# The last cross layer takes its turned context from device memory, stored there by the expert stage

## The edit

The expert stage stores `ct` of each batch to a new array in device memory, `context_turned` (16 x 128 x 1601). The copies into `ct` wait for the store of the batch before. The cross part of layer 3 leaves out `ctx` and `ldc` and has a new token `ldt` instead, which loads the turned context into `srct` in two halves once the last value product of the batch before has read it; `k` and `v` wait for that load.

```diff
+            at("ldt", 2, "ldt")                    # place 0.28 of a batch
...
+                if tok[0] in ("ctx", "ldc") and spec.ctx_t is not None or tok[0] == "ldt" and spec.ctx_t is None:
+                    continue
...
+                elif k == "ldt":
+                    if i:
+                        sp.wait_ge(a_full, a_done(("v", len(s.groups) - 1), s, i - 1))
+                    half = s.keys // 2
+                    sp.dma_start(s.srct[:, 0:half], spec.ctx_t[n][:, 0:half]).then_inc(s.c_in, 16)
+                    sp.dma_start(s.srct[:, half:s.keys], spec.ctx_t[n][:, half:s.keys]).then_inc(s.c_in, 16)
...
# TensorE, "k" and "v"
-                    pe.wait_ge(a_free, a_done(("ctx", tok[1]) if s.has_ctx else ("xt",), s, i))
+                    if spec.ctx_t is not None:
+                        pe.wait_ge(s.c_in, (i + 1) * 32)
+                    else:
+                        pe.wait_ge(a_free, a_done(("ctx", tok[1]) if s.has_ctx else ("xt",), s, i))
...
# expert stage, SyncE
+            def store_c(n):
+                if n < nb:
+                    for g in range(len(TG)):
+                        sp.wait_ge(*moved("c", (g,), n))
+                    sp.dma_start(ctx_t_d[n], ct[:]).then_inc(ct_out, 16)
...
+            store_c(0)
+            store_c(1)
             for n in range(nb):
                 load_c(n + 3)
+                store_c(n + 2)
                 store(n)
...
+            sp.wait_ge(ct_out, 16 * nb)
...
# expert stage, VectorE and ScalarE, "c"
                     wait(dve, s_full, n * QT * NCH)
+                    wait(dve, ct_out, 16 * n)
...
                     wait(act, s_full, n * QT * NCH)
+                    wait(act, ct_out, 16 * n)
...
+    ctx_t = scratch("context_turned", (B, D, S))
```

More of the change, by code:

```diff
@@ L100, in __init__ @@
     def __init__(self, name, keys, x_src, x_dst, wq, wk, wv, wo, bq, bk, bv, bo, eps, ctx=None, ctx_ln=None,
-                 q_cols=None, k_cols=None, gate=None, mlp=None, after=None):
+                 q_cols=None, k_cols=None, gate=None, mlp=None, after=None, ctx_t=None):
         self.name, self.keys, self.x_src, self.x_dst = name, keys, x_src, x_dst
@@ L107, in __init__ @@
         self.ctx_ln = ctx_ln
+        self.ctx_t = ctx_t
         self.q_cols = q_cols
@@ L1248, in expert_stages, with expert_layer @@
     return out
-def expert_layer(nc, w, x_src, x_dst, ctx_d, cols_d, rows_d, ident_d, nb):
+def expert_layer(nc, w, x_src, x_dst, ctx_d, ctx_t_d, cols_d, rows_d, ident_d, nb):
     KEYS, KT = S, -(-S // P)
@@ L1326, in expert_layer @@
         ln_st, ln_p, x_ln = sem("ln_stats"), sem("ln_small"), sem("x_ln")
+        ct_out = sem("context_out")
         u_full, u_free = sem("ring_full"), [sem(f"ring_free{i}") for i in range(RING_U)]
@@ L1787, in own, with cross @@
                          q_cols=(first_col, first_col + 1), gate=gate, after=after)
-    def cross(prefix, name, x_src, x_dst, q, q_b, kv, kv_b, wo, bo, eps, ctx_ln, q_cols, k_cols, mlp, after=None):
+    def cross(prefix, name, x_src, x_dst, q, q_b, kv, kv_b, wo, bo, eps, ctx_ln, q_cols, k_cols, mlp, after=None, ctx_t=None):
         w, b = a[prefix + kv], a[prefix + kv_b]
@@ L1792, in cross @@
                          a[prefix + q_b], part(b, 0), part(b, 1), a[prefix + bo], eps, ctx=a["ctx_1024"],
-                         ctx_ln=ctx_ln, q_cols=q_cols, k_cols=k_cols, mlp=mlp, after=after)
+                         ctx_ln=ctx_ln, q_cols=q_cols, k_cols=k_cols, mlp=mlp, after=after, ctx_t=ctx_t)
     def batches(spec):
@@ L1804, in layers @@
     expert_layer(nc, {**w1, "wq": a["L1_xcond_Wq"], "wk": a["L1_xcond_Wk"], "wv": a["L1_xcond_Wv"],
-                      "gamma": a["L1_xcond_ln_gamma"], "beta": a["L1_xcond_ln_beta"]}, xs[1], xs[2], a["ctx_1024"], cols, rows, ident, B)
+                      "gamma": a["L1_xcond_ln_gamma"], "beta": a["L1_xcond_ln_beta"]}, xs[1], xs[2], a["ctx_1024"], ctx_t, cols, rows, ident, B)
     l2_cross = cross(p2, "l2_cross", xs[2], xs[3], "Wq", "bq", "Wkv", "bkv", "Wp", "bp", 1e-5, 1e-5,
@@ L1810, in layers @@
                      dict(w1=a[p3 + "fc1_w"], b1=a[p3 + "fc1_b"], w2=a[p3 + "fc2_w"], b2=a[p3 + "fc2_b"],
-                          cols=(L3_COLS + 2, L3_COLS + 3), gate=3, eps=1e-6), after=("z", 0))
+                          cols=(L3_COLS + 2, L3_COLS + 3), gate=3, eps=1e-6), after=("z", 0), ctx_t=ctx_t)
     attention_phase(nc, "pb", [Stream("c", S, batches(l2_cross) + batches(l3_cross), 0), Stream("z", NQ, batches(l3_self), -4)], cols, rows, ident, False, {}, PLACES_LAYERS23)
```

## The program it belongs to

```python
# layer 0, cross part: the context is normalised first
kv_c = _ln(context) @ W_kvc + b_kvc
# layer 1, experts: plain context, one head
k = prototype_bank @ Wk
scores = jnp.einsum('bth,bph->btp', q, k) * H ** (-0.5)
# layer 2: normalised and modulated context
xkv = _ada_ln(x_kv, t_vec, Wss_kv, bss_kv)
kv = (xkv @ Wkv + bkv).reshape(B, Lkv, 2, nh, dh)
# layer 3, cross part: plain context, 16 heads of 8
kv = (context @ kv_w + kv_b).reshape(B, S, 2, H, HD)
attn = jnp.einsum('bhnd,bhsd->bhns', q, k) * SCALE
```

## Where the time went without the edit

| what | before |
| --- | --- |
| median of 3 runs | 5283.68 us (5279.14 to 5287.49) |
| profiled execution, span | 5282.2 us |
| PE busy | 4674.1 us, 88% |
| DVE busy | 4160.5 us, 79% |
| ACT busy | 3597.9 us, 68% |
| POOL busy | 1667.0 us, 32% |
| data moved by DMA, mean rate | 271.12 MB, 51 GB/s |

### One profiled run, no edit

One profiled execution on the slowest core, in us unless ns is written; L12 is line 12 of the kernel. 1 busy time (PEld: TensorE's weight loads), 2 busy tenths in 40 slices (PEclk: granted clock), 3 DMA queues, 4 the chain that ended last, 5 costly groups with the idle time before them and its releaser, 6 DMA issues.

```text
span 5282.2 us, 123295 instructions
## 1 busy us (share of the span) xinstructions
PE 4674.1 (88%) x47956; PEld 2177.8 (41%) x47956; DVE 4160.5 (79%) x8997; ACT 3597.9 (68%) x4899; POOL 1667.0 (32%) x2339
## 2 busy tenths in 40 slices
PE   3799999999999588866999999999999999999997
PEld 1244444444443377752333333333333443333333
DVE  4598888888888244445999999999888888888884
ACT  1377777777777344432777777777787777777776
POOL 3443443443341100014233333242323233223321
PEclk9699999999999799986999999999999999999998
DMA  2221211211210111111121212121121211111110
GB/s 51 61 65 49 67 54 49 68 52 50 65 38 29 46 34 34 29 30 58 45 61 53 69 52 69 54 63 55 55 70 52 64 44 58 50 54 57 43 48 8
DMA packets 362976, 271.12 MB, mean 51 GB/s; under 512 B 47911, under 2 KB 325002, under 8 KB 362396
## 3 DMA queue, kind: packets, MB, share of 16 engines
q1 hardware_dynamic: 362396, 263.23, 17.3%
HBM read 86.96 MB, written 12.78 MB: 19 GB/s over the span
## 4 chain that ended last, share of the span: by engine, by line
PE 38%; DVE 7%; ACT 5%; issue 4%; POOL 0%; SPq 0%; DMA 0%; ACTq 0%; POOLq 0%; DVEq 0%
PE pb_obank L1027 14%; PE pb_dbank L1040 9%; PE pb_aunit L1003 6%; DVE pb_c_maxs L699 5%; ACT pb_probs L778 4%; PE pb_aunit L1081 2%; PE pb_aunit L1074 1%; PE pb_aunit L1066 1%; PE pb_dbank L1088 1%; PE pb_aunit L1114 1%; PE pb_aunit L1108 1%; PE pb_aunit L1011 1%; PE pb_aunit L1098 1%; DVE pb_c_mbf L709 1%; PE pb_aunit L1048 0%
## 5 line engine op out<-in xcount | busy, mean ns | idle before, releaser
L699 DVE TENSOR_REDUCE pb_c_maxs<-pb_dbank 128x1 f32<-128x512 f32 (+1 forms) x3584 | 2045.5, 627 | 312.2 <-PE pb_dbank L1040 293.4
L778 ACT ACTIVATE pb_probs<-pb_aunit 128x1024 f32<-128x1024 f32 (+1 forms) x1792 | 1761.6, 1024 | 276.2 <-PE pb_aunit L1003 223.8
L699 DVE TENSOR_REDUCE pa_c_maxs<-pa_dbank 128x1 f32<-128x512 f32 (+1 forms) x1792 | 1028.3, 627 | 181.5 <-PE pa_dbank L1040 167.6
L778 ACT ACTIVATE pa_probs<-pa_aunit 128x1024 f32<-128x1024 f32 (+1 forms) x960 | 937.4, 1024 | 194.9 <-PE pa_aunit L1003 160.6
L1027 PE MATMUL pb_obank<-pb_probs,pb_c_vaug 128*9 128x256 f32 x13312 | 945.6, 381 | 2.8 <-ACT pb_probs L778 0.2
L1040 PE MATMUL pb_dbank<-pb_c_kst,pb_c_qst 62*128 62x512 bf16 (+1 forms) x4096 | 760.6, 341 | 104.6 <-DVE pb_c_maxs L699 87.5
L1003 PE MATMUL pb_aunit<-pb_c_qst,pb_c_kst 64*128 64x256 bf16 x6144 | 581.2, 272 | 64.2 <-ACT pb_probs L778 40.6
L1040 PEld LDWEIGHTS pb_dbank<-pb_c_kst,pb_c_qst 62*128 62x128 bf16 x4096 | 227.7, 93 | 649.0 <-DVE pb_c_maxs L699 466.3
L1027 PE MATMUL pa_obank<-pa_probs,pa_c_vaug 128*9 128x256 f32 x6656 | 467.0, 381 | 1.3 <-ACT pa_probs L778 0.8
L1040 PE MATMUL pa_dbank<-pa_c_kst,pa_c_qst 62*128 62x512 bf16 (+1 forms) x2048 | 405.1, 348 | 44.9 <-DVE pa_c_maxs L699 21.1
L1027 PEld LDWEIGHTS pb_obank<-pb_probs,pb_c_vaug 128*9 128x9 f32 x13312 | 243.1, 89 | 372.3 <-issue 207.0
(11 more groups left out here) (475 smaller groups left out, 6737.6 us busy)
## 6 DMA issues: line engine op xcount, KB each, us to landing
pb_c_kst<-pb_c_ksp SPq DMA_DIRECT2D x384, 200.1 KB
pa_c_kst<-pa_c_ksp SPq DMA_DIRECT2D x192, 200.1 KB
pb_c_cin<-in_ctx SPq DMA_DIRECT2D x32, 768.0 KB
pa_c_cin<-in_ctx SPq DMA_DIRECT2D x16, 768.0 KB
moe_cin<-in_ctx SPq DMA_DIRECT2D x16, 768.0 KB
pb_c_qst<-pb_c_qsp SPq DMA_DIRECT2D x384, 32.0 KB
pa_z_qst<-pa_z_qsp SPq DMA_DIRECT2D x192, 32.0 KB
pa_z_kst<-pa_z_ksp SPq DMA_DIRECT2D x192, 32.0 KB
```

The costliest lines, as they stand in the source:

```text
L699: dve.tensor_reduce(dst, dbank[N % RING_D][:, 0:cnt * width].rearrange("p (s c) -> p s c", s=cnt), AX.X, ALU.max).then_inc(d_free, 1)
L778: act.activation(probs[u % RING_P][0:rows].rearrange("p a i q -> p (a i q)"), src[0:rows, :], ACT.Exp, scale=HD ** -0.5).then_inc(a_free, 1)
```

## Expected

The prediction took TensorE, 92% busy in the last cross layer, as the limit: 26.7 us freed, a little lost to waits, the store counted zero, so 5283.7 - 24.5 = 5259.2 us. Predicted 5259 us, range 5246 to 5275.

## Timing with the edit

The kernel needs nearly the same time, 0.19% less.

The kernel with the change takes 5274.8 us (median of 19 runs, 5271.8 to 5279.92) against 5285.35 us of the kernel before (19 runs): 0.9981 of the time, 95% interval 0.9974 to 0.9988. That is 10.55 us where 24.5 were forecast.

A forecast was written before the change was run, and what follows sets the result against it.

The forecast's parts named there:

- The change takes 1.67 us of TensorE out of each of 16 batches, 26.7 us in all: Last cross layer: removing the context's transposes, pieces of 1.02 and 0.65 us per batch, frees 26.7 us of TensorE.
- A little of that will turn into waits; 24.5 us remain: Last cross layer: TensorE idles some 8% because VectorE and ScalarE hold buffers, so 24.5 of 26.7 us are gained.
- The store in the expert stage costs nothing: Expert stage: the 820 KB store per batch has about 26 us, needs 16 at 51 GB/s, so counts zero.
- The load of the turned context delays nothing; at the worst it delays the stacked keys by 2.5 us a batch: Last cross layer: same bytes, half a batch early, so no wait; at worst, queued behind key-stacking copies, it delays keys 2.5 us.
- this rival: Last cross layer: load delays keys 2.5 us in 16 batches, losing 16 x 0.9 us, 5298 us; chance of slower 0.08.
- All 16 batches gain alike: Last cross layer: the same 1.67 us of TensorE was counted for each of the 16 batches.

## Afterwards

### Why the prediction missed the size of the gain

The forecast was 24.5 us of gain; 10.55 us were measured. The main cause: the change gave back most of its gain through the order of the work that it brought along. A steady batch is one of the last cross layer behind the end of the self-attention, timed from one store of the output to the next. Taking the context's transposes out shortens it by 1.32 us (81.98 to 80.66) when the row maxima stay where they were. But the program places the maxima by a small model of the engines, in which the transposes took TensorE time and were places to put a maximum; without them twelve maxima per batch come one or two units of scores or values later, and that costs 1.22 us of the 1.32 (81.88). The kernel before with this new order and nothing else changed has batches of 83.28 us instead of 81.98, and is 0.31% slower as a whole (ratio 1.0031, 1.0019 to 1.0043). The change with the old order of the maxima took 0.9969 (0.9957 to 0.9982) of the time of before, against 0.9981 (0.9974 to 0.9988) as made.

The measured 5274.80 us still lies just inside the stated range, whose upper end was 5275. That is luck: the range had no term for the order of the work.

Point by point:

- *The change takes 1.67 us of TensorE out of each of 16 batches, 26.7 us in all.* The size was right. With the old order and with VectorE's maxima cut to half the columns, a batch is 1.60 us shorter with the change than without it (79.12 against 80.72). TensorE's busy time itself fell by less with the change as made, 1.29 us per steady batch; the matmuls of the row maxima overlap less there and cover more time (145.0 to 149.8 us in seven batches).
- *A little of that will turn into waits; 24.5 us remain.* This is the step that failed. It took TensorE's 92% share of busy time for a limit that hands nearly every freed microsecond on, and it did not ask what happens to the order of the work, though the diff removes tokens from the list that the order is worked out from. In seven steady batches TensorE was busy 9.0 us less, and the batches were 0.8 us shorter; its waits grew from 33.9 to 43.0 us, mostly scores that waited for ScalarE to empty one of two PSUM units (9.5 to 16.9 us). The longest of them, 0.84 us, stands once per batch, where two score units now follow each other with only a short maximum behind them. With the change in the old order the waits for ScalarE are 8.9 us.
- *What is left of the 1.67 us in the old order, 0.35 us*, is owed to VectorE. At half the columns all but 0.07 us of the 1.67 comes through. The matmuls of the row maxima, as many and as long in both kernels, cover 145.0 us of seven batches before and 148.2 with the change in the old order; at half the columns 136.1 and 136.8. So this wait is hidden in TensorE's busy time, and its busy share of 92% holds some waiting.
- *The order itself* costs 0.54 us a batch at half the columns (79.66 against 79.12) instead of 1.22. So it hurts through more than ScalarE alone: a VectorE that is busy 492.9 of 573.1 us has a part in it. By which waits this part arises was not separated.
- *The store in the expert stage costs nothing.* It held. 800.5 KB landed 3.5 us after issue; the copy that waits for it came 23 us later. The part of the trace from the first to the last scores of that stage was 507.5 us before and 508.4 after.
- *The load of the turned context delays nothing; at the worst it delays the stacked keys by 2.5 us a batch.* The feared delay did not come: no wait of TensorE for a transfer stands among the waits listed for the steady batches, and with the order put back and VectorE eased the batch lost its transposes but for 0.07 us. (The price of this rival was slightly off: 2.5 less 1.67 is 0.83 us a batch and not 0.9, which gives 5297 us.)
- *All 16 batches gain alike.* They did not. The first seven contexts of the layer are turned while the self-attention still runs beside it, from 3772 us on; there the change gained 7.47 us (640.65 to 633.18 us from the ninth to the last store of the self-attention's result), and the old order gained no more (633.38). Behind them, nine batches from the fourth to the thirteenth store of the output took 736.92 us with and without the change, and there the order decides. With the change for the first six batches only, the first stretch was as short (633.17 us), though the time of the whole run, 0.9989 (0.9979 to 0.9998), does not by itself set this apart from an even spread.

The Trainium skill, "Perfetto Trace Analysis", section "Identifying Performance Opportunities", says of consistent bubbles, the same gap repeating on the engine that should be saturated, that they can mean too little SBUF or PSUM for the next tile. The trace agrees in part: with the change as made, the wait of 0.84 us for a PSUM unit stands once in each of seven steady batches. But with the same two units and the old order it is gone, so here the number of units was not what had changed.

What stays open: which part of the model does the harm, the TensorE time that it no longer counts for the transposes or the places for a maximum that went with them. It was not tried. With the transposes still in place the new order costs as much (1.30 us), but through other, shorter waits, of which none for ScalarE is longer than 0.6 us, so the gap of 0.84 us is one way in which this order does harm and not the only one. The whole-run ratios of the change as made and of the change in the old order have intervals that overlap; it is the steady batches, which repeat to 0.1 us within a trace, that tell them apart. The two traces differ by 8.1 us from the expert stage's last scores to the end; the rest of the 10.55 us between the medians is not placed.

### What to carry to other kernels

Where the order of the work is computed from a list or a cost model, taking work out also changes the order of what stays: hold the order fixed once, and time the removal and the reordering apart. And look at one steady period rather than at the whole span: a period that stays the same to a tenth while an engine loses 1.3 us of busy time says at once that the saving has become waits, and the table of waits, before beside after, names the engine whose waits grew.

### What the runs showed that was not expected

- The store of 800.5 KB from 128 partitions landed in 3.5 us (3.3 to 5.3), about 234 GB/s (800.5 x 1024 bytes in 3.5 us). The estimate by the mean rate on the page of the profile before, 51 GB/s, was 16 us. That mean spreads all bytes over the whole span, while the packets of the queue that carries them take 17.3% of the 16 engines' time on the same page, so it says little about a single transfer.
- Cutting the maxima to half took VectorE from 493.8 to 327.9 us in seven batches, a third of its work, and shortened the seven batches by only 8.8 us (573.89 to 565.07). TensorE's idle time did not fall (37.7 to 38.6 us): its waits for the maxima gave way to waits of the scores for ScalarE (9.5 to 20.0 us). What fell was TensorE's busy time, from 536.2 to 526.4 us with the same number of matmuls. A busy share can hold waits.
